# Multiplying all node rows by a layer's weights before they are gathered

### What does this kernel compute?

```python
agg = segment_sum(edge_weight[:, None] * x[edge_col], edge_row)
out = concatenate([agg, x], axis=1) @ W.T          # W: 256 x 512
mu = mean(out); var = mean(square(out - mu))
out = relu((out - mu) * rsqrt(var + EPS) * gamma + beta)
x = layernorm(x + out)
```

### What does the change do?

During the sort, TensorE now multiplies the turned rows of all nodes, two tiles (a pair) at a time, by the half of the weights that belongs to the edge sum. SyncE loads the turned rows and stores the products to a new array in HBM; ScalarE copies them out of PSUM, and first takes from each row of the weights its mean over the outputs, so that the products have mean zero. The mean layer gathers rows of the new array. For fixed items the one-hot sum starts the PSUM accumulation in which the own product ends; general items keep a running sum, which an identity matmul adds. ScalarE squares straight from PSUM, VectorE scales straight from PSUM, and the copy and the centring of the inner normalisation are gone. The bounds of the weight load and of the buffers are left out below.

```diff
+    WEIGHED = -(-TILES // 2)
+    WEIGH_RING, WEIGH_FIRST, WEIGH_SECOND, WEIGH_THIRD, WEIGH_BATCH = 4, 2, 7, 2, 6
+    WEIGH_BEFORE = WEIGH_FIRST + WEIGH_SECOND
+    WEIGH_LISTED = WEIGH_BEFORE + BATCHES // 2 + WEIGH_THIRD
+    WEIGH_LAST = WEIGH_LISTED + BATCHES * WEIGH_BATCH
+    TABLES_AFTER = WEIGH_LISTED + 18 * WEIGH_BATCH
...
+                def load_turned(pair):
+                    sp.dma_start(turned[:, pair % WEIGH_RING], pair_rows(a["x_both"], pair)[:, :, D:2 * D])\
+                        .then_inc(s_turned[pair % WEIGH_RING], 16)
+
+                def keep_weighed(pair):
+                    sp.wait_ge(s_weighed, pair + 1)
+                    sp.dma_start(pair_rows(by_w, pair), weighed[:, pair % WEIGH_RING]).then_inc(s_kept[pair % WEIGH_RING], 16)
+                    if pair + WEIGH_RING < WEIGHED:
+                        load_turned(pair + WEIGH_RING)
...
+                for pair in range(TABLES_AFTER):
+                    keep_weighed(pair)
                 sp.wait_ge(s_tab, 1)
                 tables.turn(nc, sp, graphs, item_rows, s_rows, s_table)
-                sp.wait_ge(s_pads, 32)
+                for pair in range(TABLES_AFTER, WEIGHED):
+                    keep_weighed(pair)
...
+                def weigh(pair, q, lap=0):
+                    slot = pair % WEIGH_RING
+                    if q == 0:
+                        pe.wait_ge(s_turned[slot], (lap + (pair // WEIGH_RING + 1)) * 16)
+                        if not isinstance(lap, int) or pair >= 2:
+                            pe.wait_ge(s_weighed, lap * WEIGH_RING + (pair - 1))
+                    for i in range(2):
+                        last = pe.matmul(ps_w[pair % 2][:, q, :], turned[:, slot, q, i * P:(i + 1) * P], w.l0[:, i, :],
+                                         start=(i == 0), stop=(i == 1))
+                    if q == 1:
+                        last.then_inc(s_product, 1)
...
+                weigh_all(WEIGH_FIRST, WEIGH_SECOND)
+                LAP = 2 * WEIGH_RING
+                with pe.Fori(0, BATCHES // LAP) as g:
+                    for n in range(LAP):
+                        add_batch(g * LAP + n)
+                        weigh(WEIGH_BEFORE + n // 2, n % 2, g)
...
+                    if column % BATCH < WEIGH_BATCH:
+                        weigh_all(WEIGH_LISTED + column // BATCH * WEIGH_BATCH + column % BATCH, 1)
+                weigh_all(WEIGH_LAST, WEIGHED - WEIGH_LAST)
...
+                def take_weighed(pair):
+                    slot = pair % WEIGH_RING
+                    act.wait_ge(s_product, pair + 1)
+                    if pair >= WEIGH_RING:
+                        act.wait_ge(s_kept[slot], pair // WEIGH_RING * 16)
+                    act.copy(weighed[:, slot], ps_w[pair % 2][:]).then_inc(s_weighed, 1)
+
+                def list_batch(batch, first=None):
+                    for k in range(BATCH):
+                        square(batch * BATCH + k)
+                        if first is not None and k % 2:
+                            take_weighed(first + k // 2)
+                    for k in range(BATCH):
+                        clip(batch * BATCH + k)
+                        if first is not None and k % 2:
+                            take_weighed(first + WEIGH_BATCH // 2 + k // 2)
...
+                list_batch(0)
+                for pair in range(WEIGH_BEFORE, WEIGH_LISTED):
+                    take_weighed(pair)
+                for batch in range(1, BATCHES):
+                    list_batch(batch, WEIGH_LISTED + (batch - 1) * WEIGH_BATCH)
...
-                gather_rows(pool, graph, s, index, gathered, x_in, extra=2, between=between, wide=True, clear=True)
+                gather_rows(pool, graph, s, index, gathered, turned_by_w, between=between, wide=True, clear=True)
...
                 def accumulate(pair):
+                    if not pair.general:
+                        return
                     for j, k in pair.each():
-                        pass_wait(dve, s, s["a_done"], j + 1)
+                        pass_wait(dve, s, s["a_done"], pair.item + 2)
...
-                def centre_inner(pair):
...
-                def combine(pair):
...
+                def scale(pair):
                     pair.wait(dve, inner.scaled)
...
+                        dve.scalar_tensor_tensor(scaled[:, k, :], ps_b[pair.place][:, k % 2, :], inner.scale[:, k:k + 1],
+                                                 gamma[:], ALU.mult, ALU.mult).then_inc(s["scaled"], 1)
+
+                def shift(pair):
+                    dve.wait_ge(s["scaled"], pair.item + (2 + RING))
+                    dve.tensor_tensor(shifted[:, pair.both, :], scaled[:, pair.both, :],
+                                      beta[:].unsqueeze(1).broadcast_to([P, 2, D]), ALU.add).then_inc(s["shifted"], 2)
+
+                def add_x(pair):
+                        pair.wait_items(dve, s["shifted"])
...
+                run_wide_pairs(dve, graph, ((lambda p: inner.invert(dve, p), 1), (make, 5), (scale, 1),
+                                            (lambda p: outer.invert(dve, p), 0), (shift, 1),
+                                            (lambda p: outer.shift(dve, p), 0), (add_x, 1), (accumulate, 3), (centre_outer, 1)))
...
+                def measure(pair):
+                    pair.wait_items(act, s["b_done"])
                     for j, k in pair.each():
-                        act.wait_ge(s["b_done"], j + 1)
-                        act.activation(products[:, k, :], ps_b[k % 4], ACT.Identity, accum_out=inner.sum[:, k:k + 1])\
-                            .then_inc(s["products"], 1)
-
-                run_wide_pairs(act, graph, ((lambda p: outer.spread(act, p, summed), 0),
-                                       (lambda p: inner.spread(act, p, products), 2), (take, 3),
-                                       (lambda p: outer.apply(act, s, p, result, summed), 0)))
...
+                def hot_sum(pair, out, q, start):
+                    j, k = pair.each()[q]
+                    pe.wait_ge(s["in_g"][k // 2], (pair.lap + 1) * 32)
+                    pe.wait_ge(s["made"], j + 1)
+                    pe.matmul(out[:, q, :], hot[:, k, :], gathered[:, k, :], start=True, stop=not start).then_inc(s["a_done"], 1)
+
+                def own_product(pair, out, q, start):
+                    m = pair.wide + q
+                    pe.wait_ge(in_both[m], (pair.wide_lap + 1) * 16)
+                    for i in range(2):
+                        last = pe.matmul(out[:, q, :], x_t[:, m, i * P:(i + 1) * P], w[:, 2 + i, :],
+                                         start=start and i == 0, stop=not start and i == 1)
+                    return last
+
+                def free(pair):
+                    pe.wait_ge(s["scaled"], pair.item + 2)
+
+                def fixed_product(pair):
+                    if pair.general:
+                        return
+                    free(pair)
+                    for q in range(2):
+                        hot_sum(pair, ps_b[pair.place], q, True)
+                        own_product(pair, ps_b[pair.place], q, False).then_inc(s["b_done"], 1)
...
+                def general_product(pair):
+                    if not pair.general:
+                        return
+                    free(pair)
+                    for q, (j, k) in enumerate(pair.each()):
+                        own_product(pair, ps_b[pair.place], q, True)
                         pe.wait_ge(s["acc"], j + 2)
-                        for i in range(2):
-                            last = pe.matmul(ps_b[k % 4], agg_t[:, k, i * P:(i + 1) * P], w[:, i, :], start=False, stop=(i == 1))
...
+                run_wide_pairs(pe, graph, ((general_product, 2), (fixed_product, 3), (gather_sum, 3)))
...
+    most = max(ahead for _, ahead in steps)
+    looped = (PAIRS_FIXED - most) // RING
...
+    with eng.Fori(0, looped) as g:
         for n in range(RING):
             for step, ahead in steps:
-                step(WidePair(g, n + ahead))
+                step(WidePair(g, n + ahead, general=False))
+    for n in range(looped * RING, PAIRS_FIXED):
+        for step, ahead in steps:
+            step(WidePair(0, n + ahead))
+    with eng.Fori(PAIRS_FIXED // RING, hops) as g:
+        for n in range(RING):
+            for step, ahead in steps:
+                step(WidePair(g, n + ahead, general=True))
```

More of the change, by code:

```diff
@@ L456, in sort_edges @@
     assert EC % BATCH == 0
+    BATCHES = EC // BATCH
+    WEIGHED = -(-TILES // 2)
[4 more added lines that the diff above has]
+    TABLES_AFTER = WEIGH_LISTED + 18 * WEIGH_BATCH
+    assert WEIGHED % WEIGH_RING == 0 and WEIGHED >= WEIGH_LAST
     with Phase(nc, "sort") as ph:
@@ L511, in sort_edges, with pair_rows @@
         tables = Tables(ph, spread)
+        free_later = graphs[0].meta[:].rearrange("p i f -> p (i f)")
+        turned, weighed = (free_later[:, n * WEIGH_RING * 2 * D:(n + 1) * WEIGH_RING * 2 * D]
```

(144 more changed lines are left out.)

15 lines of the change are left out of this document (4 added, 11 removed).

### What does the profiler show before the change?

One profiled execution on the slowest core, in us unless ns is written; L12 is line 12 of the kernel. 1 busy time (PEld: TensorE's weight loads), 2 busy tenths in 40 slices (PEclk: granted clock), 3 DMA queues, 4 the chain that ended last, 5 costly groups with the idle time before them and its releaser, 6 DMA issues. The chain is left out here.

```text
span 6632.9 us, 139654 instructions
## 1 busy us (share of the span) xinstructions
PE 5460.0 (82%) x30346; PEld 4650.2 (70%) x30451; DVE 4244.4 (64%) x15173; ACT 4249.5 (64%) x14415; POOL 3496.1 (53%) x3366
## 2 busy tenths in 40 slices
PE   6434999995688996889999967786677775999999
PEld 2324888885577775669999956665566654888888
DVE  9776999995543332235555645555577776777777
ACT  1963999991123332137777757776577776788887
POOL 0656666656645555654444455554444443544444
PEclk9667999997899998999999978887788887999999
DMA  1033777766756665557777767775677775566666
GB/s 48 2 8 111 204 208 209 205 201 205 212 169 181 181 181 167 168 166 222 221 220 221 217 190 242 236 235 177 191 241 232 236 234 172 176 184 187 184 186 182
DMA packets 1223361, 1229.23 MB, mean 185 GB/s; under 512 B 313678, under 2 KB 1097461, under 8 KB 1222322
## 3 DMA queue, kind: packets, MB, share of 16 engines
q1 hardware_dynamic: 1071732, 1009.80, 49.9%
q0 software_dynamic: 151360, 216.47, 12.7%
HBM read 1016.75 MB, written 393.59 MB: 213 GB/s over the span
## 5 line engine op out<-in xcount | busy, mean ns | idle before, releaser
L219 POOL DMA_INDIRECT landing_first<-messages,by_dst_meta x768 | 768.2, 1000 | 805.3 <-PE l1b_ps_b L1621 386.3
L219 POOL DMA_INDIRECT landing_last<-x,by_dst_meta x384 | 458.3, 1193 | 501.7 <-PE l_ps_a L1764 409.6
L2090 POOL DMA_INDIRECT landing_last<-z,by_src_meta x408 | 416.2, 1020 | 516.3 <-PE l2b_ps_g L2361 368.4
L2090 POOL DMA_INDIRECT landing_last<-x,by_src_meta x408 | 420.7, 1031 | 334.2 <-PE l2a_ps_g L2361 140.8
L219 POOL DMA_INDIRECT landing_first<-in_x,by_src_meta x384 | 400.4, 1043 | 219.6 <-remote 99.9
L1526 DVE TENSOR_TENSOR l1a_biased<-l1a_ps_b,l_bias 128x512 f32<-128x512 f32 x192 | 132.9, 692 | 472.3 <-PE l1a_ps_b L1621 370.9
L1619 PE MATMUL l1a_ps_b<-root,l1a_x_t 128*128 128x256 f32 x1584 | 428.3, 394 | 6.7 <-issue 6.2
L1619 PE MATMUL l1b_ps_b<-root,l1b_x_t 128*128 128x256 f32 x1600 | 426.9, 389 | 0.4 <-issue 0.3
L1049 PE MATMUL l_ps_b<-l_w,l_both 128*128 128x256 f32 x1624 | 420.5, 381 | 0.2 <-issue 0.2
L1569 ACT COPY l1a_x_t<-l1a_ps_x 128x512 f32<-128x512 f32 x192 | 112.6, 587 | 479.7 <-PE l1a_ps_x L1604 339.9
L1052 PE MATMUL l_ps_b<-l_w,l_agg_t 128*128 128x256 f32 x1624 | 417.6, 380 | 0.0
(11 more groups left out here) (423 smaller groups left out, 17219.6 us busy)
## 6 DMA issues: line engine op xcount, KB each, us to landing
l_both<-in_x_both SPq DMA_DIRECT2D x416, 256.0 KB
z<-l2a_result SPq DMA_DIRECT2D x400, 152.0 KB
x<-l1b_result SPq DMA_DIRECT2D x392, 152.0 KB
l2a_x<-x SPq DMA_DIRECT2D x48, 1216.0 KB
l1b_x<-h SPq DMA_DIRECT2D x408, 128.0 KB
l1b_res<-x SPq DMA_DIRECT2D x408, 128.0 KB
l_x<-x SPq DMA_DIRECT2D x408, 128.0 KB
l1a_x<-x SPq DMA_DIRECT2D x406, 128.0 KB
```

The lines of the kernel that those rows point to most:

```text
L219: pool.indirect_dma_start(gathered[:, slot, 0:D], None, source[0:count, :], bass.IndirectOffsetOnAxis(ap=rows, axis=0), bounds_check=limit ...
L2090: pool.indirect_dma_start(gathered[:, k, :], None, x_in[0:N_NODES, :], bass.IndirectOffsetOnAxis(ap=rows, axis=0), bounds_check=limit, oob ...
```

### How long did it take before?

| | before |
|---|---|
| median of 3 runs | 6642.77 us (6634.18 to 6645.03) |
| profiled execution: time, span | 6634.64 us, 6632.9 us |
| PE, DVE, ACT, POOL busy | 5460.0, 4244.4, 4249.5, 3496.1 us |
| sort, to about 555 us: DVE in its last full stretch (470 to 530 us) | 60.00 of 60.00 us |
| mean layer, about 575 to 1500 us | 16 loads ahead and 400 items |
| a ScalarE copy of 128x512 f32 from PSUM to SBUF, in a later layer | 587 ns |
| DMA over the span, mean | 185 GB/s |

### What was expected?

TensorE was taken to bound the mean layer, then ScalarE, GpSimd and DMA at 1.9 us an item. 6643 - 123 (layer) + 45 (sort) gives 6565, with start and end 6570 us, range 6490 to 6690.

### What happened to the run time?

Slower: a run takes 3.5% more time than it did.

The changed kernel took 6865.19 us (median of 8 runs, 6832.9 to 6899.44) and the kernel before 6634.17 us (8 runs, 6614.05 to 6645.03): a ratio of 1.0346, with a 95% interval of 1.0316 to 1.0376. It is 231 us slower, where 73 us faster was forecast. The profiled execution took 6871.48 us, with a span of 6869.6 us.

The account below looks back on a forecast made before the run.

Parts of the forecast that it names:

- The sort pays 45 us: Sort: loading and storing 103 MB more makes it end near 600 us instead of near 555, 45 us lost.
- 88 MB at 242 GB/s: Sort: most of the 103 MB of added loads and stores, after 180 us, takes 364 us at that rate.
- 115 us of copies: Sort: ScalarE, busy 204 of 240 us there, takes 196 copies more at 587 ns each.
- room on TensorE: Sort: TensorE, busy 110 of 240 us, can take the added products.
- The tables: Sort: the tables turned at 420 to 470 us hold the DMA full for 50 us more (share 1.18).
- The layer goes at 1.9 us an item: Mean layer: an item takes 1.9 us, 0.32 us less, saving 123 us over 384 items.
- the 1.7 us forecast for ScalarE: Mean layer: ScalarE loses its copy out of PSUM, about 0.56 of 2.15 us, and needs near 1.7 us an item.
- the next limits: Mean layer, after TensorE's relief: ScalarE near 1.7 us an item, GpSimd near 1.8 us, and the DMA.
- the limit it was taken for: Mean layer: the DMA at 1.9 us an item needs 242 GB/s, near the most a stretch shows, 247.
- The slower way that the prediction named: Sort: TensorE's clock near 0.6, pairs about 3 us, listing to about 800 us; layer 2.05 us; about 6820 us; slower 0.19.

### Why was the prediction wrong?

**The cause.** The change puts a chain of handovers between TensorE and ScalarE, one per pair of tiles, beside GpSimd's scatters, and while GpSimd issues indirect DMAs back to back, the handovers arrive microseconds late. The mean layer starts 230 us later for it. From 192 to 320 us of the sort a pair takes 8 us, of which TensorE works under 4, and its copy starts a median of 12.07 us after its last matmul. With GpSimd's scatters held back until all pairs were weighed, and nothing else changed, a pair took 2.1 us and the weighing ended at 575.6 us in place of 788.0. Those 212 us are all but 18 of the 230 us. With the sort of before and the changed layer alone (its sums then lack the weights), the kernel took 6614.52 us beside 6628.98.

**"The sort pays 45 us" was the step that failed: it paid 230 us.** The 45 us were worked out from throughput: 88 MB at 242 GB/s, 115 us of copies, and room on TensorE. Each of these held, as the kernel with the scatters held back shows: 243 GB/s at the end of its weighing, and TensorE, ScalarE and VectorE side by side above 230 of 240 us. What was left out is that a pair passes two handovers with only two PSUM buffers between them, so that the time of a handover, not of the work, sets the pace. The trace of before held a hint: in the listing, from 180 to 420 us, VectorE was busy only 175 of 240 us and TensorE's clock was low at 0.60, with no engine full. There ScalarE may run seven columns ahead of TensorE, a reserve that the new chain of two buffers lacks; that this reserve is what covered late updates is a reading of the program, not tried.

**The tables.** They were expected to hold the DMA for 50 us, and they did (share 1.04 from 600 to 660 us). They now wait behind the first 133 pairs, and the late pairs moved them from 420 us to about 610, where TensorE stood still for 37 us, waiting for the rows of its next pair.

**"The layer goes at 1.9 us an item" failed too,** though the removed work was sized rightly. With the layer's 152 scatters moved behind its gathers, an item took 1.765 us with ScalarE full, close to the 1.7 us forecast for ScalarE. With the scatters between the gathers it stays at 2.24 us, as before the change, and no engine is full. So TensorE, which filled 537 of 540 us before, hid a second limit right beneath its own, and that limit needs the scatters beside the gathers. The forecast listed ScalarE, GpSimd and the DMA as the next limits and put the scatters at nothing but GpSimd's own time; it never asked SyncE, which even before the change waited only 16.7 us in the same 540. The DMA was not the limit it was taken for: it moved 259 GB/s in the layer without the scatters, and with half of each store cut away the pace stayed at 2.241 us at 177 GB/s.

**Which part of the layer the scatters hold up is not settled.** With SyncE's stores left out an item took 2.132 us, so SyncE's issue costs something, but GpSimd's own issues and gaps (1.84 us an item there) come close behind, and late updates may lie between. It is shown that the scatters beside the gathers cost 0.48 us an item, and not through bytes.

**The slower way that the prediction named** came close in its figures (listing to 800 us, time 6820 us; 788 and 6865 measured), for the wrong reason. It took TensorE's clock for the cause. The clock did fall, to 0.66 from 240 to 360 us, but with the scatters held back it was 0.99 for the same work: the clock was low where TensorE paused, and a pair's product, 3.75 us at the low clock against 1.89, makes under 2 of the 6 us lost. That the figures came close is luck.

### What carries over to other kernels?

Idle TensorE time and spare bandwidth are not yet room for new work: if the work is passed from engine to engine tile by tile, count the handovers and the buffers between them, and see what else runs beside it. Beside back-to-back indirect DMAs of GpSimd, take the time of a handover from that stretch of the trace, and give the chain more buffers than its work alone needs (not tried here), or move the one out of the other's way. Moving is not free: held back until the weighing was done, the scatters ran alone for 303 us, and the kernel took 6958.13 us. Before a full engine is relieved, look at the waits of every queue, SyncE's too: a queue that hardly ever waits may be the next limit.

### What did the runs show of the hardware?

While GpSimd issues indirect DMAs about every 1.4 us, updates of semaphores by TensorE and VectorE come late. From 192 to 320 us of the sort, a product's copy began 2.2 to 14.5 us after its last matmul. VectorE's own updates for its casts of ranks were recorded 1.2 to 4.0 us after the cast in nine of ten cases there. With GpSimd's scatters held back, TensorE's updates were recorded 14 or 15 ns after the matmul. VectorE ranks in both, so its work is not the cause. A pause of 3.12 us was enough for the backlog to clear. The Trainium skill, in Advanced Engine Details and Errata, section Network/Comms, gives 50 to 100 ns for a sequencer's reading of a semaphore, which is one part of such a handover and not the whole. Where GpSimd sends nothing, from 60 to 180 us, the whole handover from TensorE to ScalarE took a median of 0.04 us, of that order; beside the scatters it took 12.07 us, which no time of that order explains.

SyncE's steps slow too. In the layer of the changed kernel it issues, with start and length in us:

```profile
1019.13 0.33 SPq L1044 DMA_DIRECT2D l_both<-in_x_both  x1
...
1020.98 0.01 SPq L1044 DMA_DIRECT2D l_both<-in_x_both  x1
...
1026.24 0.01 SPq L1044 DMA_DIRECT2D l_both<-in_x_both  x1
...
1030.61 0.71 SPq L1044 DMA_DIRECT2D l_both<-in_x_both  x1
...
1032.63 0.33 SPq L1044 DMA_DIRECT2D l_both<-in_x_both  x1
...
1033.82 0.27 SPq L1044 DMA_DIRECT2D l_both<-in_x_both  x1
```

GpSimd meanwhile:

```profile
1020.20 1.41 POOL L219 DMA_INDIRECT landing_first<-by_w,by_src_meta  x1 [0.30 <-issue]
1021.92 1.03 POOL L293 DMA_INDIRECT item_records<-dst_records,places  x1 [0.30 <-issue]
...
1029.91 1.05 POOL L293 DMA_INDIRECT item_records<-dst_records,places  x1 [0.30 <-issue]
1032.54 1.02 POOL L219 DMA_INDIRECT landing_first<-by_w,by_src_meta  x1 [1.58 <-PE l_ps_b L1150]
```

Between 1020.2 and 1031 us GpSimd issues without a pause, and loads of SyncE follow each other at 4 to 5 us, many single steps of its program, even register moves, taking about 0.73 us. When GpSimd pauses for 1.58 us, they are back at 1.2 us. The Trainium skill, in DMA: Bandwidth & Descriptors, section Issuing engines are not separate DMA queues, calls the time that a sequencer takes to start a DMA "usually small relative to the DMA itself". Here SyncE, which waits only 2.4 of 540 us, spends nearly all of 2.24 us an item on one load, one store and the register steps around them, about as long as a load takes to land (about 2.5 us). The measurement decides.

What in an indirect DMA holds the others up, GpSimd's work on the descriptors or the many small writes that follow, was not tried, nor whether the recording of the trace has a part in it.
